# A bank for each of attention's four output groups, and the experts' weight loads spread over the loop

## The diff under test

Each of the four output groups gets a bank of its own: three go to score banks and one to the odd bank of `bank`. The waits are rewritten for this: a group in a score bank waits for the exponentials that read it, and scores two and three of a sequence wait for the adds that empty their banks. In the last sequence the class token's output comes after all four groups. The eleven loads of the routed experts' weights, issued together in the first iteration before, are issued one in each iteration.

```diff
-    OUT_SLOT = (1, 1, 0, 1)
+        out_homes = [t[:, 0:CHANNELS] for t in (scores[:, 0, 0], scores[:, 0, 1], scores[:, 1, 0], odd)]
...
                     if u or not isinstance(b, int) or b:
                         pe.wait_ge(exp_done, 2 * (UNITS * b + u))
+                    if u in (2, 3):
+                        pe.wait_ge(out_added, 4 * b + u)
...
-                    elif not isinstance(b, int) or b:
-                        pe.wait_ge(out_added, 4 * b - 1 + i)
+                    elif i == 0 and (not isinstance(b, int) or b):
+                        pe.wait_ge(cpt_stored, b)
+                    elif i == 1 and (not isinstance(b, int) or b):
+                        pe.wait_ge(out_added, 4 * b)
...
                 def output(b, oc, following):
+                    exped = UNITS * (b + 1) + (oc // 2 + 1 if following else 0)
                     if oc == 0:
                         pe.wait_ge(vo_lo_done, 2)
                         pe.wait_ge(feats_stored, PAIRS * b + PAIRS + 1)
                         pe.wait_ge(ct_stored, b + 1)
-                        if following:
-                            pe.wait_ge(v_done, QT * (b + 1) + QT)
-                        else:
-                            pe.wait_ge(out_added, 4 * b + 4)
-                    elif oc == 2 and following:
-                        pe.wait_ge(cpt_stored, b + 2)
-                    elif oc != 2:
-                        pe.wait_ge(out_added, 4 * b + (4 + 1 if oc == 1 else 4 + 2))
+                    if oc in (0, 2):
+                        pe.wait_ge(exp_done, 2 * exped + 2)
+                    if oc == 3 and following:
+                        pe.wait_ge(v_done, QT * (b + 1) + QT)
+                    elif oc == 3:
+                        pe.wait_ge(out_added, 4 * b + 4)
...
-                            nc.tensor.matmul(proj[:, OUT_SLOT[oc], :], ws[:, k, cols], fs[:, k, :],
+                            nc.tensor.matmul(out_homes[oc], ws[:, k, cols], fs[:, k, :],
...
                     if coming:
                         scale(t + 2)
-                    if t == -1:
-                        for name in ("gate", "up"):
-                            src = arrays[name].rearrange("(k p) n -> p k n", p=P)
-                            for k in range(KC):
-                                nc.gpsimd.dma_start(wt[name][:, k, :], src[:, k, :]).then_inc(weights_in, 16)
+                    part = t + 1
+                    if part < 2 * KC:
+                        name, k = ("gate", "up")[part // KC], part % KC
+                        src = arrays[name].rearrange("(k p) n -> p k n", p=P)
+                        nc.gpsimd.dma_start(wt[name][:, k, :], src[:, k, :]).then_inc(weights_in, 16)
+                    elif part < 2 * KC + HC:
+                        first, count = HID_CHUNKS[part - 2 * KC]
                         by_rows = arrays["down"].rearrange("(e r) n -> r e n", e=EXPERTS)
-                        for i, (first, count) in enumerate(HID_CHUNKS):
-                            nc.gpsimd.dma_start(down[0:count, :, i, :], by_rows[first:first + count]).then_inc(weights_in, 16)
+                        nc.gpsimd.dma_start(down[0:count, :, part - 2 * KC, :],
+                                            by_rows[first:first + count]).then_inc(weights_in, 16)
```

More of the change, by code:

```diff
@@ L778, in turn_cls_key @@
                         pe.wait_ge(qk_done, 8 * (b + 1) + 7)
-                    else:
-                        pe.wait_ge(out_added, 4 * b + 3)
                     for qt in range(QT):
@@ L847, in output @@
                         for n, (ws, fs) in enumerate(((o_hi, f_hi), (o_hi, f_lo), (o_lo, f_hi))):
-                            nc.tensor.matmul(proj[:, OUT_SLOT[oc], :], ws[:, k, cols], fs[:, k, :],
+                            nc.tensor.matmul(out_homes[oc], ws[:, k, cols], fs[:, k, :],
                                              start=(k == 0 and n == 0), stop=False)
-                    nc.tensor.matmul(proj[:, OUT_SLOT[oc], :], cls_out_parts[:, cols], prob_cls_t[:], start=False,
+                    nc.tensor.matmul(out_homes[oc], cls_out_parts[:, cols], prob_cls_t[:], start=False,
                                      stop=True).then_inc(out_done, 1)
@@ L962, in last_sequence @@
                         if u == 3:
-                            pe.wait_ge(out_added, 4 * SEQS)
+                            pe.wait_ge(cpt_stored, SEQS)
                             ln.pe_mean(pe, b + 2)
@@ L974, in last_sequence @@
                     weigh(b, UNITS - 1)
-                    output(b, 0, False)
+                    for oc in range(KC):
+                        output(b, oc, False)
                     pe.wait_ge(self_kept, SEQS)
@@ L984, in last_sequence @@
                     ins.then_inc(cls_out_done, 1)
[L985 to L988, removed]
                 every_sequence(pe, sequence)
@@ L1171, in add_output @@
                     cols = resid[:, oc, bass.ds(b * CHANNELS, CHANNELS)]
-                    nc.vector.scalar_tensor_tensor(cols, proj[:, OUT_SLOT[oc], :], bias_out[:, oc:oc + 1], cols,
+                    nc.vector.scalar_tensor_tensor(cols, out_homes[oc], bias_out[:, oc:oc + 1], cols,
                                                    ALU.add, ALU.add).then_inc(out_added, 1)
@@ L1318, in last_sequence @@
                     store_feats(b, 3)
-                    add_output(b, 0)
+                    for oc in range(KC):
+                        add_output(b, oc)
                     dve.wait_ge(cls_out_done, 1)
@@ L1324, in last_sequence @@
                                                 ALU.add).then_inc(cls_out_added, 1)
-                    for oc in range(1, KC):
-                        add_output(b, oc)
                 every_sequence(dve, sequence)
```

## The computation

```python
h = tok(x, ...)                                  # state-space kernel makes 16 x 256 tokens of 512
h = concat([cls_tok, h])
n = layernorm(h)
q, k, v = n @ Wq + bq, n @ Wk + bk, n @ Wv + bv  # 8 heads of 64
f = softmax(q @ k.T / sqrt(8)) @ v
h = h + f @ Wo + bo
n = layernorm(h)
shared = (sigmoid(n @ sg.T) * (n @ su.T)) @ sd.T
w, idx = top_k(softmax(n @ router_w.T), 2)       # 2 of 8 experts for each token
routed = sum over idx of w * expert_idx(n)       # in bf16, hidden size 352
return h + n + shared + routed
```

## Baseline

| what | value |
|---|---|
| median of 3 runs | 1460.07 us |
| the profiled execution | 1461.1 us |
| span of its profile | 1459.4 us |
| mean granted TensorE clock | 0.973 |
| TensorE busy | 1309.1 us (90%) |
| VectorE busy | 845.3 us (58%) |
| ScalarE busy | 713.8 us (49%) |
| GpSimd busy | 540.2 us (37%) |

### Its profile

The page is one execution under the profiler, slowest core; times in us unless marked ns, Lnnn a source line. Parts: engine busy times, 40 slices in busy tenths (PEclk is TensorE's granted clock), DMA queues, the critical chain, the costliest instruction groups (busy, mean ns, idle before and its releaser), DMA issues. The chain is left out here.

```text
span 1459.4 us, 27483 instructions
## 1 busy us (share of the span) xinstructions
PE 1309.1 (90%) x9293; PEld 1046.9 (72%) x9317; DVE 845.3 (58%) x2215; ACT 713.8 (49%) x1572; POOL 540.2 (37%) x525
## 2 busy tenths in 40 slices
PE   0798887999999999999999988499999989999998
PEld 0788756888888888888888866377677756666675
DVE  7999735555555655565555544355555445555454
ACT  4466435555556555555555534256565524444100
POOL 3888521111111111111111117366776512222764
PEclk9999998999999999999999979799999989999999
DMA  9000199400000000000000108510111133332564
GB/s 236 6 1 1 35 386 385 175 0 0 0 0 0 0 0 0 0 0 0 0 0 0 41 1 194 108 48 34 51 44 44 45 116 115 114 116 99 163 198 144
DMA packets 71693, 105.74 MB, mean 72 GB/s; under 512 B 7825, under 2 KB 56145, under 8 KB 71361
## 3 DMA queue, kind: packets, MB, share of 16 engines
q1 hardware_dynamic: 57872, 69.80, 14.4%
q0 software_dynamic: 13744, 34.94, 8.6%
HBM read 48.79 MB, written 64.59 MB: 78 GB/s over the span
## 5 line engine op out<-in xcount | busy, mean ns | idle before, releaser
L495 POOL TENSOR_TENSOR ln_pair<-ln_square 128x512 f32<-128x512 f32 (+1 forms) x33 | 43.1, 1307 | 319.3 <-ACT ln_square L519 319.3
L813 PE MATMUL bank<-qkv_input_hi,qk_weights_hi 128*128 128x256 f32 x512 | 156.1, 305 | 0.0
L1014 ACT COPY prob_t<-turned 128x512 f32<-128x512 f32 x128 | 74.8, 585 | 155.4 <-PE turned L753 155.4
L458 PE MATMUL s4d_acc<-mix,prod_re 128*128 128x128 f32 (+1 forms) x512 | 100.8, 279 | 55.1 <-DVE mix L422 44.1
L813 PE MATMUL bank<-qkv_input_hi,qk_weights_lo 128*128 128x256 f32 x512 | 145.1, 283 | 0.0
L813 PE MATMUL bank<-qkv_input_lo,qk_weights_hi 128*128 128x256 f32 x512 | 145.0, 283 | 0.0
L569 POOL TENSOR_TENSOR ln_out<-ln_centred,ln_inv 128x1024 f32<-128x1024 f32 x16 | 37.8, 2364 | 254.7 <-PE bank L828 232.4
L1002 ACT ACTIVATE prob<-scores,neg_max 128x257 f32<-128x257 f32 x256 | 120.0, 478 | 2.3 <-DVE neg_max L1124 2.3
L458 PEld LDWEIGHTS s4d_acc<-mix,prod_re 128*128 128x128 f32 x512 | 78.8, 194 | 57.0 <-issue 44.1
L813 PEld LDWEIGHTS bank<-qkv_input_hi,qk_weights_hi 128*128 128x128 f32 x512 | 97.9, 191 | 4.0 <-issue 3.7
L460 PE MATMUL s4d_acc<-mix,prod_im 128*128 128x128 f32 (+1 forms) x512 | 100.0, 277 | 0.0
(11 more groups left out here) (320 smaller groups left out, 3591.2 us busy)
## 6 DMA issues: line engine op xcount, KB each, us to landing
expert_rows_by_region<-zeros SPq DMA_DIRECT2D x34, 1024.0 KB, 10.7
expert_rows<-expert_rows_by_region SPq DMA_DIRECT2D x72, 128.0 KB, 2.0
expert_out_by_tile<-expert_out POOLq DMA_DIRECT2D x72, 128.0 KB, 2.0
out<-store SPq DMA_DIRECT2D x32, 256.0 KB, 2.7
coef<-in_x SPq DMA_DIRECT2D x4, 1024.0 KB, 14.9
gate<-in_gate POOLq DMA_DIRECT2D x4, 704.0 KB, 10.7
up<-in_up POOLq DMA_DIRECT2D x4, 704.0 KB, 22.7
kept_normed<-normed_ring SPq DMA_DIRECT2D x5, 512.0 KB, 2.6
```

The costliest lines, as they stand in the source:

```text
L458: nc.tensor.matmul(out, prod_re[:, half, k].rearrange("p a b -> p (a b)"), moving, start=True, stop=False)
L495: nc.gpsimd.tensor_tensor(self.pair[:, :, 0:w], src[:, 0:2], src[:, 2:4], ALU.add).then_inc(self.pair_done, 1)
L813: ins = nc.tensor.matmul(proj[:, query, :], ws[:, which, k, cols], xs[:, k, :], start=(k == 0 and n == 0), stop=(k == KC - 1 and n == 2))
L1014: nc.scalar.copy(prob_t[:, u % 2, :, :, 0:P], turned[:]).then_inc(turn_stored, 1)
```

## Measured

Change in run time: -2.8%.

The changed kernel took 1422.11 us, the median of 4 runs (1414.93 to 1423.28), against 1459.42 us for the kernel before in the same comparison. The ratio is 0.9715, with a 95% interval from 0.9694 to 0.9736. The profiled execution took 1423.28 us with a span of 1421.5 us; TensorE was busy for 1304.1 us of it (92%), at a mean granted clock of 0.973 as before.

What follows compares the result with a forecast made beforehand. The prediction took TensorE to set the pace in attention and a late scatter to delay the experts' start. Its terms summed as 1460 - 17 - 19 - 4 = 1420 us; it predicted 1419 us, 8 times in 10 between 1408 and 1434.

Steps and rivals of the forecast that it cites:

- Attention: Output projection: a bank for each group removes two TensorE waits, 1.16 us a sequence, 17 us over 15 sequences.
- the new waits of scores two and three: Attention: scores two and three wait for adds two and three, expected already met, as VectorE finishes within about a microsecond.
- The scatter behind the loads: Experts' start: VectorE's cast no longer waits for a scatter queued behind eleven weight loads, saving 19 us.
- The clock and GpSimd's earlier sums: Experts' start: a higher TensorE granted clock and earlier GpSimd sums save 4 us together.
- The last sequence: End of attention: the last sequence only changes order, so nothing was counted for it.
- The load in each iteration: Experts' loop: GpSimd's extra issue in each iteration hides, as GpSimd is busy 40.81 us of 60, TensorE 55.22.
- The way to a slower kernel: Experts' loop: eleven loads each delay their iteration 4.2 us, costing 46 us: 1470 us; chance of over 0.5% slower 0.02.

Runs made afterwards that it cites:

- banks alone: The changed kernel, including the last sequence's new order, but with all eleven loads back in the first iteration: 1433.31 us, ratio 0.9817.

## Looking back

### Why the prediction came out as it did

The main cause of the measured gain is attention's output projection: two waits in each of 15 sequences are gone, and the stretch from the first to the last transposition fell from 617.1 to 591.7 us. The second is the experts' loop, which fell from 305.3 to 290.8 us because a scatter no longer lands late behind the weight loads. The banks alone took the kernel to 0.9817 of its time before, the spread loads alone to 0.9897, and the product of the two, 0.9716, is the measured 0.9715.

The prediction gave 1419 us (its own terms add up to 1420) and the kernel took 1422.11 us, inside the range of 1408 to 1434 us. That the total is closer than its terms is luck: two of them missed in opposite directions by about 8 us each.

- **Attention, forecast 17 us, measured 25.4 us.** The prediction priced the two waits of the output groups by the idle time that the trace shows, 0.70 and 0.46 us, together 1.16 us a sequence. The mechanism was right: both waits vanished, and the new waits of scores two and three do not show in the trace. The step that failed is the size. From start to start of the matmuls the two gaps were worth 0.96 and 0.71 us, and 1.69 us a sequence was measured in all. Putting back the second group's wait alone lengthened the stretch by 14.3 us, 0.95 us a sequence, while the idle time shown for it was 0.70 us.
- **The scatter behind the loads, forecast 19 us, measured 19.2 us.** VectorE casts each tile's rows into a buffer that is free once an earlier scatter has landed; the prediction counted one wait for a scatter queued behind eleven loads, and none with a load to an iteration. The interval between the second and the third tile's casts fell from 34.96 to 15.8 us, and the changed kernel's scatters all landed within 3.4 us of their issue, where the first ones took 28.0 to 30.3 us before. With all eleven loads issued at tile 4 instead, the cast that needs the next scatter waited there, 45.4 us after the first load was issued; at the start of the loop it was 46.6 us. So it is the order in the queue and not the place in the program. Nor is it only that the DMA engines were full: in the kernel before, SyncE issued a transfer of 512 KB on its own queue at 903.4 us, amid the burst, and it landed after 9.0 us, ahead of the scatters that GpSimd had issued from 896.4 us on. The Trainium skill, page "DMA: Bandwidth & Descriptors", section "Two DMAs through the same engine are not ordered", says that within one queue of one DMA engine descriptors start in order but are pipelined. The trace has landings and not starts, and these fit: the last load and the first scatter, issued 9 us apart, landed within about a microsecond of each other.
- **The clock and GpSimd's earlier sums, forecast 4 us more, measured 4.7 us less.** The prediction counted 4 us, without a sum behind it, for a higher TensorE clock and for layernorm sums that GpSimd would make sooner. This step failed. The clock after the old wait was worth little: it was 0.60 from 928 to 937 us, and the interval between casts that holds this was only 0.55 us longer than after the change (16.27 against 15.72 us). GpSimd's sums did come earlier, with the first cast instead of 8.1 us after it, but they and its residual add then met VectorE's ranking of the experts. Operations of 0.29 us took up to 2.31 us, the mask for which TensorE waits came 2.5 us later than with the banks alone, and the interval between the first two casts was 15.9 us against 12.80 us before; with the banks alone it was 13.6 us. Another 2.1 us went ahead of the first cast: the class token's small matmuls now end the last sequence, and the first sixteen router matmuls ran at the lower clock level, 3.56 us instead of 1.92 us. With the old order put back they took 1.92 us again, but the collision grew and the kernel's ratio, 0.9728, was not told apart from 0.9715. The experts' loop as a whole gave 14.5 us where 23 us were forecast for its start.
- **The last sequence, forecast nothing, measured 3.2 us.** That stretch fell from 21.9 to 18.7 us; in other runs with the new order it was 16.7 to 16.8 us, at a higher granted clock (0.80 against 0.68). With the old order on the new banks it took 19.7 us. The shares of order, banks and clock were not separated further.
- **The load in each iteration, forecast free, is free.** From the fourth tile on the intervals between casts are 15.7 and 19.2 us with a load in them, as they were without.

The way to a slower kernel that was named, each load holding its iteration up by 4.2 us, did not occur: the intervals with a load are as long as those without, and no cast waited for a scatter.

What stays open are 2.1 us at the start and 3.0 us in the final sums by which this execution was longer. The change touches neither; the clock was lower in both (0.95 against 0.97 at the start, 0.95 against 0.98 in the final sums), but no run was made to separate that.

### What to carry to other kernels

A gap in a stream of matmuls is to be read from start to start, not as the idle time shown: the wait shown as 0.70 us cost 0.95 us each time, because drawn durations overlap (0.28 us drawn, 0.12 us from start to start) and the second matmul after a gap came 0.22 us behind the first. Bulk loads that share a queue with small transfers on which a loop waits belong one to an iteration here: with eleven at once the cast that needed the scatter behind them came 45 to 47 us after the first load was issued, at the start of the loop and at tile 4 alike. And before an engine off the critical path is freed earlier, see which engine it will then run beside: here some 2.5 us of the gain went to VectorE operations that stretched next to GpSimd's.

### What the hardware showed unexpectedly

VectorE's 128x128 operations with two operands in SBUF last 0.29 us alone, but beside GpSimd's tensor operations most of them end about 0.15 us after one of these: in the changed kernel one lasted 2.31 us, to 860.26 us, beside an add that ended at 860.11 us. One that started together with a GpSimd operation, at 856.89 us, kept its 0.29 us. The kernel before has this too in later tiles: there one took 1.24 us, to 946.85 us, beside a sum that ended at 946.69 us. Its first tile was spared, as GpSimd was issuing loads then. The trace draws this as a longer operation and not as idle time, so it is in no list of waits. The Trainium skill, page "SBUF — State Buffer", section "SBUF: two separate sides", calls the port pair that VectorE and GpSimd share "an exclusive lock, not a bandwidth split", and counts a VectorE operation with two SBUF inputs among those that need it when the GpSimd operation reads SBUF. The trace agrees: each stretched operation listed here lasted until the GpSimd operation beside it was over.
